# End of block 1, slot attention and retention in a four-block kernel: bank assignment, order of the tail, values per head group, and the order of retention's small pieces

### Which function is being tuned?

```python
x = _layernorm(x + _L0_attn_ref(x, ...))   # block 1: softmax attention, 16 heads of 16
x = _layernorm(x + _L0_ffn_ref(x, ...))    # block 2: slots and experts
x = _layernorm(x + _L1_attn_ref(x, ...))   # block 3: retention, 8 heads of 32
x = _layernorm(x + _L1_ffn_ref(x, ...))    # block 4: local attention and gated MLP, depth 2

# block 2: 16 slots query the tokens, each slot has its expert, tokens query the slots
q = jnp.broadcast_to(slot_query, (Bx, NS, D))
o = q + _mha(q, x, x, d_Wq, d_bq, d_Wk, d_bk, d_Wv, d_bv, d_Wo, d_bo)
h = _layernorm(o.reshape(Bx, E, S, D), e_ln_g, e_ln_b)
u = silu(einsum('besd,edf->besf', h, e_W1) + e_b1)
g = silu(einsum('besd,edf->besf', h, e_Wg) + e_bg)
o = o + (einsum('besf,efd->besd', u * g, e_W2) + e_b2).reshape(Bx, NS, D)
out = _mha(x, o, o, c_Wq, c_bq, c_Wk, c_bk, c_Wv, c_bv, c_Wo, c_bo)

# block 3
S = g * S + k_t[..., :, None] * v_t[..., None, :]
y_t = jnp.einsum('bhde,bhd->bhe', S, q_t)
mean = out.mean(axis=(1, 3)); var = out.var(axis=(1, 3))   # per channel group of a head
out = ((out - mean) * rsqrt(var + EPS)).reshape(B, L, D) * gn_weight + gn_bias
out = out @ Wo.T
```

### Which lines change?

- Block 1's last two units have no maxima beside them, so their exponentials' scores go through five banks (3, 4, 0, 1, 2) instead of two. The small tasks of the tail alternate between banks 7 and 6.
- TAIL: the gathering of the last softmax denominators comes first; slot 0 goes ahead of the turns of sequence 6, slot 3 ahead of the scaling.
- The gathered token sums are the moving operand against d_Wv (four heads at a time, 32 weight columns each, in a padded layout whose bias is per partition) where they were the stationary operand before; the result is already channel-major, so the transposes of tmp fall away and d_Wo is laid out in padded form. GpSimd adds c_bo after the slots, not within them. The slots' residual and norm take fewer VectorE instructions. Four queries (not six) run before the experts; the others go between the experts' pieces.
- Retention: state, key transposes and statistics use banks 2 and 3, the output projection banks 4 and 5, and the ring of banks 0 and 1 keeps q, k, values and turns. Statistics of the two halves are joined. The group norm and the layer norm are applied on ScalarE, the latter one slot later, and the order within a slot changes.

Block 1's closing and block 2's head:

```diff
@@ -184,15 +185,26 @@
...
+        self.misc_tail = Ring([7, 6], tail, self.misc.counts)
+        self.misc_last = uses[-1]
     def steps1(self):
         for u in range(-LAG, UNITS):
             for t in range(TILES):
                 yield u, t
+
+    def bank1(self, use):
+
+        return self.psum[:, self.misc_tail.bank(use) if use in self.misc_tail.place else self.misc.bank(use)]
+
+    def exp_bank1(self, k):
+
+        late = (UNITS - LAG) * TILES * UNIT
+        return 3 + k % 2 if k < late else (3, 4, 0, 1, 2)[(k - late) % 5]
...
+                    late = k - (UNITS - LAG) * TILES * UNIT
+                    if late >= 5:
+                        w.wait_ge("a_e", k - 4)
+                    elif late >= 2:
+                        w.wait_ge("a_m", 4 * TILES * UNITS)
+                    elif k >= 2:
                         w.wait_ge("a_e", k - 1)
-                    e.matmul(self.psum[:, 3 + k % 2], stack[:, 1, j, t * P:(t + 1) * P], stack[:, 0, j, :],
+                    e.matmul(self.psum[:, self.exp_bank1(k)], stack[:, 1, j, t * P:(t + 1) * P], stack[:, 0, j, :],
                              start=True, stop=True).then_inc(s["a_exp"], 1)
                 if j == 1 and before is not None:
...
@@ -605,11 +632,8 @@
         for u, t in self.steps1():
             for task in self.at1[u, t]:
                 self.gpsimd1_task(e, w, *task)
-        for kind, unit, index in TAIL:
-            if kind == "s":
-                self.gpsimd2_slot(e, w, unit)
-            else:
-                self.gpsimd1_task(e, w, kind, unit, index)
+        for task in TAIL:
+            self.gpsimd1_task(e, w, *task)
     def gpsimd1_task(self, e, w, kind, unit, index):
         s, own = self.s, self.ownp1
@@ -719,9 +743,11 @@
 ORDER2 = [(m, 4 * q + j) for q in range(4) for m in ("e_W1", "e_Wg", "e_W2") for j in range(4)]
 QUERIES = [(b, f) for b in range(SEQS) for f in range(CHUNKS)]
-TAIL = [("apply", 6, 0), ("gather", 7, 0), ("turn0", 6, 0), ("turn1", 6, 0), ("s", 0, 0), ("s", 1, 0), ("inverse", 7, 0), ("s", 2, 0), ("scale", 7, 0), ("scale", 7, 1),
-        ("proj", 7, 0), ("proj", 7, 1), ("s", 3, 0), ("proj", 7, 2), ("proj", 7, 3), ("norm", 7, 0), ("s", 4, 0), ("apply", 7, 0), ("s", 5, 0), ("turn0", 7, 0), ("turn1", 7, 0),
+TAIL = [("gather", 7, 0), ("apply", 6, 0), ("s", 0, 0), ("turn0", 6, 0), ("turn1", 6, 0), ("s", 1, 0), ("inverse", 7, 0), ("s", 2, 0), ("s", 3, 0), ("scale", 7, 0), ("scale", 7, 1),
+        ("proj", 7, 0), ("proj", 7, 1), ("proj", 7, 2), ("proj", 7, 3), ("norm", 7, 0), ("s", 4, 0), ("apply", 7, 0), ("s", 5, 0), ("turn0", 7, 0), ("turn1", 7, 0),
         ("s", 6, 0), ("s", 7, 0), ("s", 8, 0), ("s", 9, 0)]
+
+FIRST_QUERIES = 4
...
@@ -739,13 +765,17 @@
...
+        self.W2["d_Wv"] = split(wv, CHUNKS, CH)
         self.ring2_at = r.at
         r = Columns(self.arena, self.R, gathered)
         self.padded = r.take(CHUNKS * EXPERTS * 32)
...
@@ -819,33 +852,30 @@
         g3 = split(self.gathered, CHUNKS, H2, P)
         w.wait_ge("s_gath", SEQS)
-        w.wait_ge("l_dw", 32)
+        w.wait_ge("l_dw", 48)
         w.wait_ge("a_out", 32)
-        for hd in range(H2):
+
+        for g in range(4):
             for c in range(CHUNKS):
-                i = e.matmul(ps[:, 6, hd * 16:hd * 16 + 16], g3[:, c, hd], W["d_Wv"][:, c, hd * 16:hd * 16 + 16], start=c == 0, stop=c == 1)
+                for j in range(4):
+                    at = c * CH + (4 * g + j) * 16
+                    i = e.matmul(ps[32 * j:32 * j + 32, 6, g * P:(g + 1) * P], self.wv_d[:, at:at + 32], g3[:, c, 4 * g + j], start=c == 0, stop=c == 1, skip_group_check=True)
         i.then_inc(s["h_mm"], 1)
         self.tensor2_queries(e, w, (0,))
         w.wait_ge("h_v", 1)
-        for c in range(CHUNKS):
-            i = e.transpose(ps[:, 3, c * P:(c + 1) * P], self.tmp2[:, c * P:(c + 1) * P], self.ident)
+        for g in range(4):
+            i = e.matmul(ps[:, 0, 0:256], self.headsT[:, g], self.wo_d[g // 2][:, g % 2], start=g == 0, stop=g == 3)
         i.then_inc(s["h_mm"], 1)
-        self.tensor2_queries(e, w, (1,))
-        w.wait_ge("h_v", 2)
-        for c in range(CHUNKS):
-            i = e.matmul(ps[:, 0, 0:256], self.oT[:, c], W["d_Wo"][:, c], start=c == 0, stop=c == 1)
-        i.then_inc(s["h_mm"], 1)
-        self.tensor2_queries(e, w, (2,))
+        self.tensor2_queries(e, w, (1, 2))
         w.wait_ge("h_v", 3)
-        for c in range(CHUNKS):
-            i = e.transpose(ps[:, 1, c * P:(c + 1) * P], self.o2[:, c * P:(c + 1) * P], self.ident)
-        i.then_inc(s["h_mm"], 1)
-        self.tensor2_queries(e, w, (3, 4))
-        w.wait_ge("h_v", 5)
         for c in range(CHUNKS):
             i = e.transpose(ps[:, 2, c * P:(c + 1) * P], self.h2[:, c * P:(c + 1) * P], self.ident)
         i.then_inc(s["h_mm"], 1)
-        self.tensor2_queries(e, w, (5,))
+        w.wait_ge("h_v", 2)
+        for c in range(CHUNKS):
+            i = e.transpose(ps[:, 5, c * P:(c + 1) * P], self.o2[:, c * P:(c + 1) * P], self.ident)
+        i.then_inc(s["h_mm"], 1)
+        self.tensor2_queries(e, w, (3,))
         hT = split(self.padded, CHUNKS, EXPERTS, 32)
...
@@ -1077,33 +1107,32 @@
     def vector2(self, e, w):
         s, S, ps, own = self.s, self.S, self.psum, self.own1
         o, h, tmp, st = self.o2, self.h2, self.tmp2, self.st2
+        w.wait_ge("s_turn", 2 * SEQS)
+        e.tensor_tensor(o, S("d_bo"), S("slot"), ALU.add).then_inc(own.up(), 1)
         w.wait_ge("h_mm", 1)
-        e.tensor_tensor(tmp, ps[:, 6, 0:256], S("d_bv"), ALU.add).then_inc(s["h_v"], 1)
+        e.tensor_tensor(self.headsT, split(ps[:, 6], 4, P), spread(S("d_bv"), [P, 4, P]), ALU.add).then_inc(s["h_v"], 1)
         e.tensor_copy(self.chosen[0:EXPERTS], spread(self.ident[0:EXPERTS, 0:EXPERTS], [EXPERTS, EXPERTS, 32])).then_inc(own.up(), 1)
         w.wait_ge("h_mm", 2)
-        e.tensor_copy(self.oT, split(ps[:, 3, 0:256], CHUNKS, P)).then_inc(s["h_v"], 1)
-        w.wait_ge("h_mm", 3)
-        e.tensor_tensor(o, ps[:, 0, 0:256], S("d_bo"), ALU.add).then_inc(own.up(), 1)
         w.wait_ge(own.sem, own.n)
-        e.tensor_tensor(o, o, S("slot"), ALU.add).then_inc(s["h_v"], 1)
-        w.wait_ge("h_v", 3)
+        e.tensor_tensor(o, o, ps[:, 0, 0:256], ALU.add).then_inc(s["h_v"], 1)
+        w.wait_ge("h_v", 2)
         e.bn_stats(st[:, 0:6], o).then_inc(own.up(), 1)
         w.wait_ge(own.sem, own.n)
         e.bn_aggr(st[:, 6:8], st[:, 0:6]).then_inc(s["h_p"], 1)
-        w.wait_ge("h_mm", 4)
-        e.tensor_copy(self.oT, split(ps[:, 1, 0:256], CHUNKS, P)).then_inc(s["h_v"], 1)
+        w.wait_ge("h_p", 1)
+        e.scalar_tensor_tensor(h, o, st[:, 6:7], S("e_lng"), ALU.subtract, ALU.mult).then_inc(own.up(), 1)
         w.wait_ge("h_p", 3)
-        e.tensor_scalar(h, o, st[:, 6:7], st[:, 8:9], ALU.subtract, ALU.mult).then_inc(own.up(), 1)
         w.wait_ge(own.sem, own.n)
-        e.tensor_tensor(h, h, S("e_lng"), ALU.mult).then_inc(own.up(), 1)
-        w.wait_ge(own.sem, own.n)
-        e.tensor_tensor(h, h, S("e_lnb"), ALU.add).then_inc(s["h_v"], 1)
+        e.scalar_tensor_tensor(h, h, st[:, 8:9], S("e_lnb"), ALU.mult, ALU.add).then_inc(s["h_v"], 1)
...
@@ -1161,19 +1190,16 @@
-    def gpsimd2_slot(self, e, w, n):
-        c = n - 2
-        if c >= 0:
-            w.wait_ge("s_take", c + 1)
-            e.tensor_tensor(self.x_nat[:, c], self.x_nat[:, c], repeated(self.S("c_bo"), TILES), ALU.add).then_inc(self.s["s_bias"], 1)
-
     def gpsimd2(self, e, w):
         s, st, own = self.s, self.st2, self.ownp1
+        w.wait_ge("s_take", SEQS)
         e.memset(self.padded, 0.0).then_inc(s["h_zero"], 1)
         w.wait_ge("h_p", 1)
         e.tensor_scalar(st[:, 9:10], st[:, 7:8], EPS, None, ALU.add).then_inc(s["h_p"], 1)
         w.wait_ge("h_p", 2)
...
@@ -1258,17 +1286,14 @@
         self.state3 = [split(ring.take(3 * P), 3, P) for _ in range(2)]
         self.yn3 = [split(ring.take(2 * TOKENS), 2, TOKENS) for _ in range(2)]
         few = Columns(self.arena, self.R + 8224, self.R + 8224 + 512)
-        self.st3 = [few.take(32) for _ in range(2)]
+        self.st3 = split(few.take(64), 2, 32)
         self.norm3 = [few.take(64) for _ in range(2)]
         uses = []
         for n in range(SLOTS3):
-            a, b, c, d = n < SEQS, 0 <= n - 1 < SEQS, 0 <= n - 2 < SEQS, 0 <= n - 3
-            uses += [("q", n, 0), ("q", n, 1)] * a + [("st", n - 1, 0), ("st", n - 1, 1)] * b + [("turn0", n - 3, 0), ("turn1", n - 3, 0)] * d
-            uses += [("k", n, 0), ("k", n, 1), ("nat", n, 0), ("nat", n, 1), ("kt", n, 0), ("kt", n, 1)] * a
-            uses += [("wo", n - 2, 0), ("wo", n - 2, 1)] * c + [("stat", n - 1, 0), ("stat", n - 1, 1)] * b
+            uses += [("q", n, 0), ("q", n, 1), ("k", n, 0), ("k", n, 1), ("nat", n, 0), ("nat", n, 1)] * (n < SEQS)
+            uses += [("turn0", n - 3, 0), ("turn1", n - 3, 0)] * (0 <= n - 3)
         self.ring3 = Ring([0, 1], uses, {
```

(170 more changed lines are left out.)

77 lines of the change are left out of this document (40 added, 37 removed).

### What does the profiler show before the change?

One profiled execution on the slowest core, in us unless ns is written; L12 is line 12 of the kernel. 1 busy time (PEld: TensorE's weight loads), 2 busy tenths in 40 slices (PEclk: granted clock), 3 DMA queues, 4 the chain that ended last, 5 costly groups with the idle time before them and its releaser, 6 DMA issues.

```text
span 2560.8 us, 42694 instructions
## 1 busy us (share of the span) xinstructions
PE 2334.7 (91%) x16381; PEld 1379.9 (54%) x16432; DVE 1663.7 (65%) x4331; ACT 1228.2 (48%) x2774; POOL 725.9 (28%) x717
## 2 busy tenths in 40 slices
PE   5899999998789798886889999999999999999997
PEld 2333333333552476665556666666666666666664
DVE  5777777775530275665787667766777677776753
ACT  2655555555222251110566565566556655565540
POOL 2232223220110131111443333333333333333311
PEclk7999999999899899997999999999999999999999
DMA  8233333332219502000000000000000000000001
GB/s 293 90 108 97 108 102 99 110 118 79 90 68 412 245 2 87 22 18 36 1 5 5 5 3 4 5 5 30 3 12 30 28 13 18 5 22 22 19 21 37
DMA packets 70970, 158.59 MB, mean 62 GB/s; under 512 B 6336, under 2 KB 48432, under 8 KB 63184
## 3 DMA queue, kind: packets, MB, share of 16 engines
q1 hardware_dynamic: 68464, 146.68, 16.3%
q0 software_dynamic: 2304, 9.18, 1.6%
HBM read 116.52 MB, written 35.13 MB: 59 GB/s over the span
## 4 chain that ended last, share of the span: by engine, by line
PE 70%; DVE 16%; ACT 4%; DMA 4%; issue 2%; POOL 2%; SPq 1%; another core or an unknown queue 0%; POOLq 0%; DVEq 0%; ACTq 0%
PE banks L1846 9%; PE banks L1824 6%; PE banks L1705 6%; PE banks L245 4%; PE banks L1719 4%; PE banks L213 4%; PE banks L221 3%; PE banks L1806 3%; PE banks L1325 3%; PE banks L1749 2%; PE banks L284 2%; PE banks L265 2%; PE banks L1764 2%; DVE arena L2355 2%; DMA arena<-in_e_Wg 2%
## 5 line engine op out<-in xcount | busy, mean ns | idle before, releaser
L439 DVE TENSOR_REDUCE arena<-banks 128x1 f32<-128x512 f32 x512 | 323.8, 682 | 113.1 <-PE banks L213 113.0
L354 ACT ACTIVATE arena<-banks 128x512 f32<-128x512 f32 x512 | 279.4, 595 | 165.6 <-PE banks L221 144.1
L1846 PE MATMUL banks<-arena 128*128 128x512 f32 x640 | 293.2, 594 | 6.3 <-DVE arena L2063 5.9
L1916 ACT ACTIVATE arena<-arena 128x256 f32<-128x256 f32 (+1 forms) x512 | 286.3, 562 | 3.4 <-DVE arena L2016 3.1
L2154 POOL TENSOR_TENSOR arena<-arena 128x512 f32<-128x512 f32 x128 | 162.8, 1272 | 401.3 <-DVE arena L2047 401.2
L1705 PE MATMUL banks<-arena 128*128 128x512 f32 x512 | 245.4, 602 | 5.7 <-DVE arena L2047 4.9
L213 PE MATMUL banks<-arena 96*128 96x512 bf16 x512 | 203.8, 400 | 20.5 <-DVE arena L439 12.4
L2150 POOL TENSOR_TENSOR arena<-arena 128x16 f32<-128x16 f32 x64 | 187.5, 2930 | 5.3
L1846 PEld LDWEIGHTS banks<-arena 128*128 128x128 f32 x640 | 116.5, 190 | 131.8 <-issue 119.6
L221 PE MATMUL banks<-arena 128*128 128x512 bf16 x461 | 175.6, 384 | 3.3 <-ACT arena L354 1.8
L1888 ACT ACTIVATE arena<-arena 128x256 f32<-128x256 f32 (+1 forms) x256 | 102.1, 471 | 154.4 <-DVE arena L1992 154.4
(11 more groups left out here) (302 smaller groups left out, 4421.4 us busy)
## 6 DMA issues: line engine op xcount, KB each, us to landing
arena<-in_e_W SPq DMA_DIRECT2D x32, 1024.0 KB, 12.1
arena<-stacks SPq DMA_DIRECT2D x64, 384.0 KB, 4.5
arena<-in_e_Wg SPq DMA_DIRECT2D x16, 1024.0 KB, 14.5
stacks<-arena SPq DMA_DIRECT2D x32, 384.0 KB, 2.5
stacks<-arena SPq DMA_DIRECT2D x32, 256.0 KB, 2.7
arena<-dens POOLq DMA_DIRECT2D x32, 256.0 KB, 4.5
arena<-in_xT SPq DMA_DIRECT2D x8, 512.0 KB, 9.0
stacks<-arena SPq DMA_DIRECT2D x32, 128.0 KB, 2.5
```

Source lines behind the costliest of these rows:

```text
L354: e.activation(ex[:, j], self.psum[:, 3 + k % 2], ACT.Exp).then_inc(s["a_e"], 1)
L439: e.tensor_reduce(mx[:, t, j:j + 1], self.psum[:, k % 3], AX.X, ALU.max, negate=True).then_inc(s["a_m"], 1)
L1846: i = e.matmul(bank, weights[:, c], self.hT[:, c], start=c == 0, stop=c == 1)
L1916: k = e.activation(pr[:, h, at:], pr[:, h, at:], ACT.Exp, bias=mx[:, h:h + 1], scale=rn[:, h:h + 1], accum_out=den[:, h:h + 1])
```

### How long did it take before?

| | |
|---|---|
| time, median of 3 runs | 2562.2 us (2560.79 to 2566.89) |
| profiled execution | 2562.65 us, span 2560.8 us |
| TensorE busy (PE) | 2334.7 us, 91% |
| VectorE busy (DVE) | 1663.7 us, 65% |
| ScalarE busy (ACT) | 1228.2 us, 48% |
| GpSimd busy (POOL) | 725.9 us, 28% |
| chain that ended last | PE 70%, DVE 16%, ACT 4%, DMA 4% |
| 664 to 735 us (slots) | PE busy 61.0 of 71 us |
| 735 to 762 us (slots' values, first queries) | PE busy 24.7 of 27 us |
| 788 to 852 us (experts) | DMA share 1.01, 421 GB/s |
| 1180 to 1217 us (end of retention) | PE busy 20.7 of 37 us |

### What was expected?

TensorE, with holes, was taken to bound the kernel where the change acts, and the weights' DMA the experts between. Gains of 3 + 10 + 6 + 8 + 5.5 + 31 = 63.5 us gave 2499 us, range 2482 to 2525.

### What happened to the run time?

The edit saved 2.7% of the run time.

The changed kernel takes 2493.5 us (median of 4 runs, 2491.8 to 2501.7) against 2563.2 us before: 69.7 us less, ratio 0.9733 with a 95% interval of 0.9708 to 0.9759. The forecast was 2499 us, with a range of 2482 to 2525.

A forecast was written before the change was run, and what follows sets the result against it.

The forecast's parts named there:

- Five banks for the last exponentials: End of block 1: five banks instead of two let ScalarE run on, some 3 us over eight steps.
- The tail's order and the slots: 628 to 664 us: moved slots fill some 10 of 14 us; without GpSimd's bias beside VectorE's normalising, some 6 us return.
- The slots' values: d_Wv stage: 32-wide weights in four groups take an estimated 2.5 us instead of 10.3, gaining 8 us.
- Fewer queries ahead of the experts: Between the d_Wv stage and the experts: four queries instead of six and one transpose step less, 5.5 us.
- The experts follow: Experts, bound by their weights' DMA: starting earlier moves their end by the same amount.
- Retention: Retention: a sequence falls from 30.0 to 26 us, 4 less seven times, and 3 in the drain: 31 us.
- the feared outcome: Retention's reordered waits close a loop 10 us longer than 30 us, about 2577 us; chance of slower 0.02.

### Why was the prediction right, and which of its terms were off?

The time of 2493.5 us lies inside the forecast range of 2482 to 2525, and the gain of 69.7 us near the forecast 63.5. The main cause of it is that holes in TensorE's work were filled or removed, ahead of the experts (37.5 us gained by their start) and in retention (28.6 us): TensorE's idle time fell by 40.2 us. Its busy time fell by 30.6 us as well. Some of that is work in a cheaper form, the slots' values; a large part of the rest goes with the clock, which was low behind several of the holes. The granted clock rose from 0.969 to 0.977 over the span. With its two levels (1.2 and 2.4 GHz) that is some 44 us less at the lower one, and up to 22 us of busy time (an estimate).

The sum came this close in part by luck. Two terms were too high (the banks and retention), two too low (the tail with the slots, the queries), and the attention behind the experts was not in it. In the traced executions the gain is 70.8 us. Term by term:

- Five banks for the last exponentials: forecast 3 us over eight steps. Block 1's last values matmuls ended 0.8 us earlier, and with two banks put back alone the slots' values began only 0.3 us later, both within the scatter of the traces (kernels with the same work up to there differ by 1.9 us). Read step by step, the five banks save 0.3 us in each of four steps, 1.3 us in all. This term was mis-sized: the other four steps also hold a projection of 1.73 us and are bound by TensorE.
- The tail's order and the slots: forecast 10 + 6 us, measured 21.8. The old order put back alone moved the slots' values by 11.4 us and the whole kernel by 13.8, with TensorE busy 21.4 of 36 us instead of 29.8 and its clock at 0.79 instead of 0.95. GpSimd's addition put back alone moved them by 4.8 us: beside it a VectorE instruction on 128x512 float32 elements took 1.47 us, alone 0.49, and three of these lay on the chain. The remaining 5.6 us were not isolated; projections in two banks, which now run back to back (8.73 us for four), and the higher clock may lie in them. The Trainium skill, in "SBUF — State Buffer", section "SBUF: two separate sides", says that GpSimd shares one port pair with VectorE instructions of certain forms (a two-port mode, or two inputs in SBUF), as an exclusive lock held for a whole instruction. The trace agrees with it in that the 1.47 us instruction ended 0.3 us after the 2.00 us GpSimd addition, and its twin took 0.49.
- The slots' values: forecast 8 us, measured 8.4. The 64 matmuls with 128-wide weights and 16 moving columns took 10.34 us, bound by their weight loads (10.2 us busy); with 32-wide weights in four groups and 128 moving columns they take 1.95. The size came right by the row, but the row held more than the form: for 6.5 of the 10.34 us the granted clock was 0.50. At the pace of the part at 1.00 the old form would have taken some 7.2 us, so about 3 of the 8.4 are the clock (an estimate). No run had the old form without the low clock.
- Fewer queries ahead of the experts: forecast 5.5 us, measured 6.5 from values to experts (17.4 to 10.9). With six queries put back alone the experts began 5.5 us later, and the kernel took 2506.1 us. This came although the residual norm's last instruction now takes 2.24 us beside GpSimd's moved additions.
- The experts follow: right. From their first matmul to the keys behind them they take 110.6 us, 110.4 before, so an earlier start is an earlier end.
- Missing from the sum: the attention behind the experts takes 77.8 us instead of 82.7. The granted clock in its first 30 us was 0.66 before and 0.83 after, and 1.00 behind them in both. With six queries ahead of the experts, and so two fewer in their third round, it took 81.1 us at 0.72. But with only GpSimd's addition moved back it also took 81.1 at 0.72, with the queries in place, so the queries are not the only thing that decides it; what else does stays open.
- Retention: forecast 31 us, as 4 us in each of seven sequences and 3 in the drain; measured 28.6, and 27.8 with retention's part alone on the kernel before. Here two errors stood against each other. A middle sequence takes 24.4 us, not the 26 forecast, which is 5.6 less than the 30.0 of three of them and 3.9 less than the 28.3 of the others; but the first three sequences gained 1.2, 0.5 and 3.3 us only. TensorE's idle time in a middle sequence fell from 3.8 us to 0.7. About 2 of that was the wait behind the statistics, and where the clock was low behind it (0.60), the projections there took 5.41 us and not 3.72. The forecast 3 us in the drain did not come: from the last of the outputs' matmuls to block 4 it is 30.8 us, 30.6 before. The last sequences' statistics, norms and turns have no other work to hide behind. The norm itself is shorter there (2.08 us for four on ScalarE, 3.27 on VectorE), but the last output projection ends 21.4 us behind that matmul, where it was 20.6.
- The price of the feared outcome, 15 us above the time before, was too low by the prediction's own count: a loop 10 us longer in each of seven sequences is 70 us, against 32.5 us of the other gains, and so 37.5 above.

With a wait of the same kind put back in front of retention's projections the kernel took 2514.5 us, 21 us more. In its traced execution retention took 17.3 us more: 2.7 us a slot where the clock stayed at 1.00, 4.2 where it fell to 0.57, which was one slot of five, and 2.2 behind these slots. So the wait that the change removed is shown as a cause, and the lowered clock as a part of its price in some slots only. The Trainium skill, in "TensorE: Matmul & The Clock Gate", section "A second HAM failure mode: psum-queue depth-cycling", tells of a kernel whose small idle spells between groups of matmuls made the clock fall and rise again, at a cost between bursts. The trace agrees for one hole of five, behind which four projection passes took 3.43 us; behind the other four the clock stayed, and they took 1.99.

The feared outcome, new waits that close a loop longer than 30 us, did not occur: TensorE waits for VectorE's masks 0.7 us a sequence, and for other engines 1.2 us in six sequences together.

### What carries over to other kernels?

Where one engine is the bound, price each hole on it as its length, plus in some of its occurrences what the work behind it loses at the lowered clock, read from rows of the same group at either level. Look at the granted clock of a row before pricing the form of its work by it. Fill a long trip (here two DMAs and GpSimd, some 12 us) with independent work that sits further down the engine's own queue, and count gains per bank only for steps that the banks bind. A GpSimd instruction beside a short VectorE one on a critical chain can be worth moving, but look at what it lands beside.

### What was not expected of the hardware?

- The same 2 to 2.5 us hole, in the same place of consecutive slots, left the clock at 1.00 in some and brought 0.57 to 0.60 in others, in the kernel before (three of five sequences) and in the one with the hole put back (one of five).
- Behind the experts, where TensorE had waited for DMA, the attention took 77.8 us in four traces, with the granted clock at 0.83 in its first 30 us, 81.1 in three (0.77, 0.72 and 0.72) and 82.7 in the kernel before (0.66). The work is the same; behind these 30 us the clock was 1.00 in all eight.
- In the slots' values the granted clock fell from 1.00 to 0.50 while TensorE was busy all through the step (10.34 of 10.34 us), with 0.8 us idle just ahead of it. The kernel with retention's part alone shows the same (10.60 us, 0.50 in the last 7.1). In the changed form of this step it stayed at 1.00. A weight load took 110 ns there (32 columns wide), against a median of 192 before (128 wide), and the matmuls of the four groups overlapped: 64 of 274 ns each in 1.95 us.
